# Folded keys on 64x64 quarters of the array, and another order of transposed probabilities, Gram and state products

## The diff under test

The folded keys (A) are made in 64x64 quarters, two instructions of 64 weight columns in place of one of 128. The first half of the transposed probabilities is made at the start of a step, the second where the first was, on TensorE, ScalarE and VectorE alike. G goes from place 4 to place 3 of slot 0, ST from the end of slot 2 into slot 3. In slot 3 the split of the transposed inputs (`act_tr`, `dve_tr`) is done earlier.

```diff
--- before.py
+++ after.py
@@ -206,14 +206,14 @@
 
 
     ORDER = {
-        "G": ((0, 4), (0, 7), (0, 8)), "GT": ((0, 5), (0, 7), (0, 8)),
+        "G": ((0, 3), (0, 6), (0, 8)), "GT": ((0, 5), (0, 7), (0, 8)),
         "B0": ((0, 7), (0, 8), (1, 0)), "B1": ((0, 7), (0, 8), (1, 0)),
         "B2": ((1, 1), (1, 1), (1, 3)), "B3": ((1, 1), (1, 1), (1, 3)),
         "T1": ((1, 5), (1, 8), (1, 10)), "T0": ((1, 7), (1, 9), (2, 0)),
         "R": ((1, 8), (2, 0), (2, 9)),
         "A0": ((2, 2), (2, 3), (2, 5)), "A2": ((2, 2), (2, 3), (2, 5)),
         "A1": ((2, 7), (2, 8), (2, 10)), "A3": ((2, 7), (2, 8), (2, 10)),
-        "ST": ((2, 8), (2, 8), (3, 1)),
+        "ST": ((3, 1), (3, 1), (3, 3)),
         "SB": ((3, 7), (3, 8), (3, 10)), "SW": ((3, 7), (3, 8), (3, 10)),
         "Q0": ((3, 8), (4, 0), (4, 0)), "Q1": ((3, 8), (4, 1), (4, 2))}
     FIRST_ORDER = {
@@ -439,8 +439,11 @@
             for r in range(PAIRS):
                 for g, mate in enumerate(mates):
                     d = slice(g * NKV, (g + 1) * NKV)
-                    last = pe.matmul(pws[bank_of(mate)][:, r * NKV:(r + 1) * NKV], wqx[d, r, c], kraw[d, r, :],
-                                     start=True, stop=True)
+                    for o in range(2):
+                        rows = slice(o * NKV, (o + 1) * NKV)
+                        last = pe.matmul(pws[bank_of(mate)][rows, r * NKV:(r + 1) * NKV],
+                                         wqx[d, r, c.start + rows.start:c.start + rows.stop], kraw[d, r, :],
+                                         start=True, stop=True)
                     if r == PAIRS - 1 and g == 0:
                         last.then_inc(s["prep_made"], 1)
         else:
@@ -549,6 +552,8 @@
         has_sim, has_z, has_prev, has_xT, has_x1T = parts(it, slot)
         n = 4 * it + slot
         prep = lambda place: [pe_prep(pe, x, j, par(it - j)) for x, j in at("pe", slot, place, it)]
+        if has_prev:
+            pe_pT(pe, n - 1, (slot - 1) % 2, 0)
         if has_sim:
             pe_sim(pe, it, slot, 0)
         prep(1)
@@ -556,7 +561,7 @@
             pe_sim(pe, it, slot, 1)
         prep(2)
         if has_prev:
-            pe_pT(pe, n - 1, (slot - 1) % 2, 0)
+            pe_pT(pe, n - 1, (slot - 1) % 2, 1)
         prep(3)
         if it == -1:
             pe_z(pe, it, slot)
@@ -574,8 +579,6 @@
         if has_z and it != -1:
             pe_z(pe, it, slot)
         prep(5)
-        if has_prev:
-            pe_pT(pe, n - 1, (slot - 1) % 2, 1)
         prep(6)
         if has_prev:
             pe_pB(pe, n - 1, it if slot else it - 1, (slot - 1) % 4, 0)
@@ -661,6 +664,8 @@
         q = slot % 2
         prep = lambda place: [act_prep(act, x, j) for x, j in at("act", slot, place, it)]
         prep(0)
+        if has_prev:
+            act_pT(act, n - 1, 0)
         if has_x1T:
             need(act, "nmr1", n + 4)
             need(act, "o_taken", n - 4)
@@ -670,10 +675,12 @@
             act_exp(act, n, q, 0)
         prep(3)
         if has_prev:
-            act_pT(act, n - 1, 0)
+            act_pT(act, n - 1, 1)
         if has_sim:
             act_exp(act, n, q, 1)
         prep(5)
+        if slot == 3:
+            act_tr(act, n, slot, has_x1T, has_xT)
         if tile_exists(n - 2):
             need(act, "nmr2", n - 1)
             act.wait_ge(s[f"x2_stored{(slot - 2) % 4}"], 16 * (it if slot >= 2 else it - 1) + 1)
@@ -681,18 +688,14 @@
             act.wait_ge(s[f"out_stored{(slot - 2) % 4}"], 16 * (it if slot >= 2 else it - 1) + 1)
             act_norm(act, 3, q, h2[:, q, :], o_sb[:, (slot - 2) % 4, :], "out_ready")
         prep(6)
-        if has_x1T or has_xT:
-            need(act, "tr_made", n + 5)
-            hi, _, src = tr_views(slot, has_x1T, has_xT)
-            act.activation(hi, src, ACT.Copy).then_inc(s["tr_hi"], 1)
+        if slot != 3:
+            act_tr(act, n, slot, has_x1T, has_xT)
         prep(7)
         if (it, slot) == (NB - 1, 1):
             ff["act_transposes"](act, 0, 1)
             ff["act_transposes"](act, 0, 2)
         if tail_tile(it, slot) is not None:
             ff["act_up"](act, 0, tail_tile(it, slot))
-        if has_prev:
-            act_pT(act, n - 1, 1)
         prep(8)
         if (it, slot) in ((NB - 1, 0), (NB - 1, 1)):
             ff["act_transposes"](act, 0, 3 * slot)
@@ -709,6 +712,12 @@
             ff["act_weights"](act, 0, 0, 0, 3)
         if slot == STATE_SLOT and has_state(it):
             act_sums(act, it)
+
+    def act_tr(act, n, slot, has_x1T, has_xT):
+        if has_x1T or has_xT:
+            need(act, "tr_made", n + 5)
+            hi, _, src = tr_views(slot, has_x1T, has_xT)
+            act.activation(hi, src, ACT.Copy).then_inc(s["tr_hi"], 1)
 
     def act_exp(act, n, q, h):
         need(act, "sim_taken", 2 * n + h + 1)
@@ -779,6 +788,8 @@
             dve.wait_ge(s["o_taken"], n - 1)
             dve_stats(dve, 2, n - 2, q, h2[:, q, :])
         prep(1)
+        if has_prev:
+            dve_pT(dve, n - 1, 0)
         if has_sim:
             dve_max(dve, n, 0)
         prep(2)
@@ -791,7 +802,9 @@
             dve_shift(dve, n, q, 1)
         prep(5)
         if has_prev:
-            dve_pT(dve, n - 1, 0)
+            dve_pT(dve, n - 1, 1)
+        if slot == 3:
+            dve_tr(dve, n, slot, has_x1T, has_xT)
         if has_sim:
             need(dve, "exp_made", 2 * n + 2)
             dve.tensor_reduce(zsum[:, :], prob[:, q, :].rearrange("p (g j) -> p g j", j=NKV),
@@ -805,21 +818,14 @@
         if it == -1:
             dve_h1(dve, n, q)
         prep(8)
-        pT_first = slot >= 2 and it < NB - 1
-        if has_prev and pT_first:
-            dve_pT(dve, n - 1, 1)
-        if has_x1T or has_xT:
-            need(dve, "tr_hi", n + 5)
-            hi, lo, src = tr_views(slot, has_x1T, has_xT)
-            dve.tensor_tensor(lo, src, f32(hi), ALU.subtract).then_inc(s["tr_taken"], 1)
+        if slot != 3:
+            dve_tr(dve, n, slot, has_x1T, has_xT)
         prep(9)
         if (it, slot) == (NB - 1, 1):
             ff["dve_transposes"](dve, 0, 1)
             ff["dve_transposes"](dve, 0, 2)
         if tail_tile(it, slot) is not None:
             ff["dve_up"](dve, 0, tail_tile(it, slot))
-        if has_prev and not pT_first:
-            dve_pT(dve, n - 1, 1)
         prep(10)
         if (it, slot) == (NB - 1, 0):
             ff["dve_free"](dve)
@@ -831,6 +837,12 @@
             ff["dve_small"](dve)
         if has_z and it != -1:
             dve_h1(dve, n, q)
+
+    def dve_tr(dve, n, slot, has_x1T, has_xT):
+        if has_x1T or has_xT:
+            need(dve, "tr_hi", n + 5)
+            hi, lo, src = tr_views(slot, has_x1T, has_xT)
+            dve.tensor_tensor(lo, src, f32(hi), ALU.subtract).then_inc(s["tr_taken"], 1)
 
     def dve_h1(dve, n, q):
```

## What the kernel has to compute

```python
x = _layernorm(x + attn(x))
x = _layernorm(x + xattn(x, ctx_1024, mask))
x = _layernorm(x + ffn(x))

# attn
states = jnp.einsum('kbhnd,kbhne->kbhde', ks, vs)      # two states of each head
out = jnp.einsum('bhnd,bhde->bhne', q, jnp.prod(states, axis=0))
out = layernorm(out) * ln_g + ln_b
return out @ Wo + bo
# xattn
sim = jnp.einsum('bhid,bhjd->bhij', q, k) * SCALE
attn = jax.nn.softmax(sim, axis=-1)
return merge_heads(jnp.einsum('bhij,bhjd->bhid', attn, v)) @ Wout.T + b_out
```

## Where the time went without the edit

| | before |
|---|---|
| median of 3 runs | 1297.62 us (1297.03 to 1300.28) |
| profiled execution, its own time | 1299.4 us |
| its span | 1297.7 us |
| TensorE busy | 1234.5 us, 95% |
| VectorE busy | 861.7 us, 66% |
| ScalarE busy | 557.4 us, 43% |
| GpSimd busy | 585.2 us, 45% |
| granted TensorE clock, mean | 0.99 of full speed |
| chain that ended last | TensorE 69%, VectorE 15%, ScalarE 4% |

### One profiled run, no edit

How to read it: one execution, slowest core, us unless ns; L and a number is a source line. 1 busy time by engine, 2 the same in 40 slices (tenths; PEclk the granted TensorE clock), 3 DMA queues, 4 the chain that set the end, 5 groups by cost and what they waited for, 6 DMA issues and landing times.

```text
span 1297.7 us, 25250 instructions
## 1 busy us (share of the span) xinstructions
PE 1234.5 (95%) x9488; PEld 1073.6 (83%) x9488; DVE 861.7 (66%) x1694; ACT 557.4 (43%) x1097; POOL 585.2 (45%) x968
## 2 busy tenths in 40 slices
PE   7977999999999999999999999988999999999998
PEld 6866888888888888888888888876788998899898
DVE  5544888888888888888888878888634224323435
ACT  2133555555555555555555555555434213312420
POOL 2232665656556556565565565656342122112201
PEclk9997999999999999999999999999999999999999
DMA  9920011111010110110101111140021111021001
GB/s 244 235 62 31 24 44 43 33 50 50 25 59 26 49 42 34 50 50 26 58 23 53 42 34 50 34 131 21 30 93 46 66 66 48 18 66 66 1 1 34
DMA packets 92765, 69.96 MB, mean 54 GB/s; under 512 B 45666, under 2 KB 86371, under 8 KB 92644
## 3 DMA queue, kind: packets, MB, share of 16 engines
q1 hardware_dynamic: 90612, 67.67, 17.8%
q10 hardware_dynamic: 2032, 0.66, 0.3%
HBM read 42.09 MB, written 26.22 MB: 53 GB/s over the span
## 4 chain that ended last, share of the span: by engine, by line
PE 69%; DVE 15%; ACT 4%; issue 4%; POOL 1%; DVEq 0%; POOLq 0%
PE ob L137 7%; PE ob L138 6%; PE ob L139 6%; PE sim L137 5%; PE sim L138 5%; PE sim L139 5%; PE pw L442 5%; DVE prob L856 3%; DVE mx L851 3%; PE pt L497 3%; PE pw L452 2%; PE pt L139 2%; PE pt L138 2%; PE pt L137 2%; PE pw L137 2%
## 5 line engine op out<-in xcount | busy, mean ns | idle before, releaser
L1613 POOL TENSOR_TENSOR w_lo<-w_raw,w_hi 128x2048 fp32r<-128x2048 f32 x16 | 73.7, 4609 | 222.6 <-ACT w_hi L1553 169.4
L137 PE MATMUL ob<-b_hi,pT_hi 128*128 128x256 f32 x512 | 154.3, 301 | 2.4 <-DVE pT_lo L863 2.4
L138 PE MATMUL ob<-b_lo,pT_hi 128*128 128x256 f32 x512 | 143.7, 281 | 0.0
L139 PE MATMUL ob<-b_hi,pT_lo 128*128 128x256 f32 x512 | 143.3, 280 | 0.0
L955 POOL TENSOR_TENSOR prob<-prob,rz 128x512 f32<-128x512 f32 x128 | 130.9, 1044 | 11.3 <-DVE rz L801 11.3
L715 ACT ACTIVATE prob<-prob 128x512 f32<-128x512 f32 x128 | 81.0, 633 | 112.1 <-DVE prob L856 112.0
L870 POOL TENSOR_SCALAR ve<-mv 128x1 f32<-128x1 f32 x128 | 27.9, 218 | 223.9 <-DVE mv L763 223.4
L137 PEld LDWEIGHTS ob<-b_hi,pT_hi 128*128 128x128 f32 x512 | 96.8, 189 | 14.6 <-DVE pT_lo L863 7.9
L497 PE MATMUL pt<-ident,prob 128*128 128x128 f32 x512 | 78.8, 276 | 29.1 <-DVE pT_lo L863 29.0
L851 DVE TENSOR_REDUCE mx<-sim 128x8 f32<-128x512 f32 x128 | 87.7, 685 | 18.8 <-PE sim L139 17.7
L497 PEld LDWEIGHTS pt<-ident,prob 128*128 128x128 f32 x512 | 58.5, 140 | 49.6 <-issue 40.1
(11 more groups left out here) (244 smaller groups left out, 3751.9 us busy)
## 6 DMA issues: line engine op xcount, KB each, us to landing
xraw<-in_x SPq DMA_DIRECT2D x16, 512.0 KB, 3.8
kv_scratch<-stage SPq DMA_DIRECT2D x32, 256.0 KB, 4.5
x_scratch<-x SPq DMA_DIRECT2D x64, 128.0 KB, 1.7
out_x<-o_sb SPq DMA_DIRECT2D x64, 128.0 KB, 1.7
w_raw<-in_L_ffn_experts_inter SPq DMA_DIRECT2D x8, 1024.0 KB, 5.0
w_raw<-in_L_ffn_experts_out SPq DMA_DIRECT2D x8, 1024.0 KB, 7.5
kraw<-kv_scratch SPq DMA_DIRECT2D x16, 256.0 KB, 2.9
vraw<-kv_scratch SPq DMA_DIRECT2D x16, 256.0 KB, 2.8
```

The source lines that it names most:

```text
L137: pe.matmul(out, lh, rh, start=first, stop=False)
L138: pe.matmul(out, lh, rl, start=False, stop=False)
L139: return pe.matmul(out, ll, rh, start=False, stop=last)
```

## A guess before measuring

The prediction took TensorE to bound the attention loop, stopped mainly by the second transposition's wait for VectorE. Its sum was 1297.6 - 24 (transpositions) - 14 (folded keys) + 6 (new waits), about 1266 us, range 1250 to 1288 us.

## Measured

Change in run time: -3.5%.

The changed kernel took 1252.14 us (median of 4 runs, 1250.88 to 1253.98) against 1297.95 us before (4 runs): a ratio of 0.9646 with a 95% interval of 0.9627 to 0.9664, 45.8 us or 3.5% faster. The profiled execution has a span of 1251.0 us at a granted clock of 0.989.

What follows compares the result with a forecast made beforehand.

Steps and rivals of the forecast that it cites:

- What bounds the kernel: Attention loop: TensorE sets the time, stopped by the second probability transposition waiting for VectorE to take the first, 29.0 us idle.
- The transpositions, 24 us: TensorE's second transposition of the probabilities: moving the first to the step's start wins back some 24 of 29.0 us idle.
- The folded keys, 14 us: Folded-key groups, twice a batch: 64 weight columns a load give 1.55 us instead of 2.00, 14 us in all.
- The slack at the start of a step, at least 1.5 us: Step boundary: GpSimd's two probability products end at least 1.5 us before the next step begins.
- New waits, 6 us: Later state product, about 2 us later at VectorE, GpSimd waiting for it, fuller early steps on VectorE and ScalarE: 6 us lost.
- The way to the slower side: GpSimd and TensorE held up about 3 us a batch, 64 small products as long as 32: near 1320 us; slower 0.07.

## Looking back

### Why the prediction was right, and where its terms were off

The prediction was 1266 us in a range of 1250 to 1288 us; measured were 1252.14 us, inside the range, 2 us from its fast end. The forecast gain was 32 us and the measured one 45.8 us, and nearly all of the difference is one term, the folded keys. The main cause of the measured outcome is two gains of about equal size, which add up: the folded keys on quarters alone brought 25 us (1272.4 against 1298.4 us) and the transposed probabilities moved alone brought 25 us by the ratio of 0.9807 (23.6 us by the medians, 1273.4 against 1296.9 us); 45.8 us is what both, with the smaller moves, gave together.

**What bounds the kernel.** It was said that TensorE sets the time in the attention loop and that its largest stop is the second transposition's wait for VectorE's take-over of the first, 29.0 us. That is right: with the transpositions moved alone, TensorE's waits of this kind fall from 29.0 to 1.5 us, and the kernel is 25 us faster.

**The transpositions, 24 us.** Forecast were 24 of the 29 us; measured were 25 us (interval 22.8 to 27.2 from the ratio). The term holds.

**The folded keys, 14 us.** The term for making the folded keys in 64x64 quarters was mis-sized: it measured 25 us. The mechanism held as far as it was tested: shorter products in more blocks of the array, with row halves that overlap. That column halves overlap too fits the times, and no run shows it by itself. The size came from the state product, whose 64 instructions take 0.76 us or 48 ns for each four, though its four blocks are strips of 32 columns over all 128 rows and not 64x64 quarters, and from a load taken to shrink with its columns: an estimate of 95 to 100 ns for each four instructions and 1.55 us a group. Measured are 1.16 us a group, 72 ns for each four. With the row halves taken one after the other a quarter instruction takes 30 ns and one of 128 columns 106 ns: halving the columns cut the time of an instruction to less than a third, where the estimate let only the load shrink. The shorter time counted in full, since with the quarters alone the idle time ahead of the transpositions stayed at 29.2 us.

**The slack at the start of a step, at least 1.5 us.** It was said that GpSimd's probabilities are ready 1.5 us or more before the next step, which now begins with their transposition. This failed, at a small price. In the changed kernel TensorE waits 11.3 us in 19 places for the normalised probabilities, about 0.3 us a batch in the middle of the loop, and its transpositions start 0.44 us later behind the product ahead of them than with 128 weight columns and the same order. The slack had been read in a step of the old length; the change took 0.84 us from each group of folded keys and put the state product (0.76 us) behind the boundary, both out of that very step, while GpSimd's product starts after statistics that VectorE makes near the end of its step. With 128 weight columns and the whole order the same wait is 7.1 us in 4 places.

**New waits, 6 us.** The forecast was that the later state product, through GpSimd, and more work early in a step on VectorE and ScalarE cost 6 us. The size was about right: by the ratios the quarters alone gained 25.4 us and the transpositions with the Gram product 27.1 us, and the changed kernel gained 45.9 us, some 6.6 us less than the two together. The path was another. In the changed kernel it is, as far as its trace shows, the missing slack above, 0.44 us a batch, and a single wait for the state that grew from 4.0 to 7.3 us. With the same order and 128 weight columns, the later state product and the earlier split of the transposed inputs cost 7 us together, and there TensorE's next query product waits for VectorE's split of the operands before it in the bank, 7.8 us in 14 places, a wait that the changed kernel doesn't have. The Gram product's move, which the prediction gave no term, removed a wait of 6.2 us for ScalarE's copy and was worth 2 to 3.5 us, within the intervals.

**The sum.** From the ratios one on top of the other: 25 (transpositions), 2 (Gram), minus 7 (state product and split), and 26 (quarters, 0.9846 to 0.9646) are 46 us. This adds up by its making; what tests it is that the quarters brought about the same on the kernel before (25.4 us) and on the new order (26 us). The forecast sum missed by 13.9 us, and 12 of them are the quarters. That the time still fell into the range owes something to the range's width. The way to the slower side, small products as long as the old ones and 3 us of new waits a batch, didn't come: it would have needed 31 ns for a quarter instruction, which is what the row halves one after the other give (30 ns), and not four quarters in turn.

### What to carry to other kernels

When a bound engine waits for a buffer that another engine empties, put its own work between the two uses of it and let the other engine empty it before its longer work; here the same instructions in another order gave 25 us. When a product has half-depth operands (64 rows), also cut its weight columns so that consecutive instructions fall on different quarters, and check the order in which they are issued: row halves in turn, a group was 1.65 times (quarters) and 1.70 times (128 columns) faster than with one row half after the other. Read a slack again for the step as it will be after the change, and price each move of a bundle by itself: of these, the state product's place and the earlier split cost 7 us together where they were measured.

### What the runs showed of the hardware

Float32 products of 64 rows and 64 moving columns, at the full granted clock in the loop, took for each instruction: 62 ns with 128 weight columns and row halves in turn, 106 ns on one row half after the other; 18 ns with 64 weight columns and all four quarters in turn, 30 ns on one row half after the other. Each is a group's time over its number of instructions; the record of a single one lasts longer, 272 ns with 128 weight columns and 218 ns with 64. That doubling the number of instructions, with the same multiplications in all, took a group from 2.00 to 1.16 us was more than expected.

TensorE's clock can fall while it is shown as busy. In the kernel with 128 weight columns and one row half after the other, TensorE had no idle time in the loop, yet seven of ten batches had a mean granted clock of 0.97, and they took 54.0 to 54.1 us where the three at full clock took 52.2 to 52.4. In one of the seven the clock was 0.50, the level of 1.2 GHz, right behind a group of 3.39 us. With quarters in the same order, and with row halves in turn, it stayed at 1.00.

The Trainium skill, "TensorE: Matmul & The Clock Gate", in the section "Part 3: Packing small matmuls — row/col tiling", states that a load of weights overlaps with products in flight only when the row group differs. The runs agree for the row halves: without a change of row half, the group of 128-column instructions grew from 2.00 to 3.39 us and that of quarter instructions from 1.16 to 1.91 us. The "only" doesn't fit the state product, and there the measurement decides: its 64 instructions all use the full 128 rows and go through four strips of 32 columns in turn, and they take 0.76 us, 12 ns each, while the record of one of its loads lasts 109 ns and of one of its products 196 ns. What part of the 30 ns of a quarter instruction on one row half is load and what is product no run here separates.
